# Attention scores from 64 rows of one head instead of a zero-padded pair, with units of one parity

**Trace summary.** The page is one execution under the profiler, slowest core; times in us unless marked ns, Lnnn a source line. Parts: engine busy times, 40 slices in busy tenths (PEclk is TensorE's granted clock), DMA queues, the critical chain, the costliest instruction groups (busy, mean ns, idle before and its releaser), DMA issues.

```text
span 221.2 us, 4377 instructions; the slowest of 8 cores (217.1 to 221.2 us)
## 1 busy us (share of the span) xinstructions
PE 186.1 (84%) x1657; PEld 148.2 (67%) x1657; DVE 144.0 (65%) x444; ACT 109.5 (50%) x251; POOL 67.3 (30%) x91
## 2 busy tenths in 40 slices
PE   7977885599858999999999999999995687798661
PEld 5764652367535678999998999999994336355340
DVE  3225789448794378975447784758356675878973
ACT  2013861368217562235442334444878447898062
POOL 8801499703526600117310010000002611343111
PEclk9998899979996999999999999999999666999997
DMA  5999302201400400001100000000000000000001
GB/s 86 302 311 341 126 11 84 52 0 47 138 20 36 145 0 0 4 0 42 56 0 3 0 3 1 1 3 0 3 0 0 3 0 0 0 3 4 1 0 47
DMA packets 4853, 10.37 MB, mean 47 GB/s; under 512 B 608, under 2 KB 2016, under 8 KB 4704
## 3 DMA queue, kind: packets, MB, share of 16 engines
q1 hardware_dynamic: 4832, 10.09, 15.3%
HBM read 9.82 MB, written 0.26 MB: 46 GB/s over the span
## 4 chain that ended last, share of the span: by engine, by line
PE 59%; DVE 12%; POOL 9%; ACT 8%; DMA 4%; issue 3%; SPq 2%; POOLq 0%; DVEq 0%; ACTq 0%
PE bank L949 12%; PE bank L926 7%; PE bank L927 7%; PE bank L928 7%; DMA x_in<-in_L_attn_x 4%; PE bank L688 3%; PE bank L816 3%; PE bank L708 3%; DVE probs L1407 2%; PE bank L765 2%; POOL hidden L480 2%; POOL silu_g L474 2%; PE bank L833 1%; ACT w_down L594 1%; PE bank L777 1%
## 5 line engine op out<-in xcount | busy, mean ns | idle before, releaser
L639 ACT ACTIVATE silu_g<-bank 128x256 f32<-128x256 f32 x64 | 24.5, 386 | 41.1 <-PE bank L928 38.7
L926 PE MATMUL bank<-tt_hi,gu_hi 128*128 128x256 f32 x128 | 39.5, 308 | 0.5 <-DVE hidden L1361 0.5
L1361 DVE TENSOR_TENSOR hidden<-silu_g,bank 128x256 f32<-128x256 f32 x64 | 26.0, 417 | 20.8 <-ACT silu_g L639 20.6
L927 PE MATMUL bank<-tt_lo,gu_hi 128*128 128x256 f32 x128 | 35.8, 279 | 0.0
L928 PE MATMUL bank<-tt_hi,gu_lo 128*128 128x256 f32 x128 | 35.7, 279 | 0.0
L949 PE MATMUL bank<-w_down,hidden 128*128 128x128 f32 x256 | 34.4, 276 | 0.2
L949 PEld LDWEIGHTS bank<-w_down,hidden 128*128 128x128 f32 x256 | 31.4, 191 | 0.8 <-issue 0.5
L443 POOL TENSOR_SCALAR_AFFINE_SELECT probs<-probs 128x256 f32<-128x256 f32 (+1 forms) x24 | 13.1, 553 | 59.8 <-DVE probs L1407 59.8
L495 POOL TENSOR_TENSOR gu_lo<-ratio,gu_hi 128x512 fp32r<-128x512 f32 x16 | 20.4, 1288 | 25.5 <-ACT gu_hi L646 25.3
L926 PEld LDWEIGHTS bank<-tt_hi,gu_hi 128*128 128x128 f32 x128 | 24.2, 189 | 1.7 <-issue 1.2
L927 PEld LDWEIGHTS bank<-tt_lo,gu_hi 128*128 128x128 f32 x128 | 24.2, 189 | 0.2
(11 more groups left out here) (246 smaller groups left out, 378.6 us busy)
## 6 DMA issues: line engine op xcount, KB each, us to landing
ratio<-in_gu SPq DMA_DIRECT2D x16, 256.0 KB, 2.8
w_down<-in_L_ffn_down_proj SPq DMA_DIRECT2D x1, 2048.0 KB, 17.7
probs<-in_wd SPq DMA_DIRECT2D x3, 512.0 KB, 7.2
late<-in_late SPq DMA_DIRECT2D x1, 679.5 KB, 11.1
ratio<-in_wmod_b SPq DMA_DIRECT2D x1, 640.0 KB, 12.8
x_in<-in_L_attn_x SPq DMA_DIRECT2D x2, 128.0 KB, 8.2
out<-x_a SPq DMA_DIRECT2D x2, 128.0 KB, 1.9
ratio<-in_wmod_a SPq DMA_DIRECT2D x1, 128.0 KB, 6.7
```

What stands on the lines that cost most here:

```text
L639: act.activation(silu_g[:, c % 2, :], GU[i][c % len(GU[i])][:, 0:T], ACT.Silu).then_inc(silu_done.of(i), 1)
L926: pe.matmul(dst, gu_hi[:, n, c, :], tt_hi[i][:, :], start=True, stop=False, skip_group_check=True)
L927: pe.matmul(dst, gu_hi[:, n, c, :], tt_lo[i][:, :], start=False, stop=False, skip_group_check=True)
L1361: dve.tensor_tensor(hidden[:, (i * NCH + c) % HIDDEN, :], silu_g[:, c % 2, :], GU[i][c % len(GU[i])][:, T:2 * T], ALU.mult).then_inc(hidde ...
```

**Starting point.**

| | before |
|---|---|
| time, median of 3 (lowest to highest) | 222.57 us (222.08 to 223.43) |
| profiled execution, time | 222.93 us |
| its span on the slowest core | 221.2 us |
| PE busy | 186.1 us (84%) |
| DVE busy | 144.0 us (65%) |
| ACT busy | 109.5 us (50%) |
| POOL busy | 67.3 us (30%) |
| chain that ended last | PE 59%, DVE 12%, POOL 9%, ACT 8% |

**Reference program.**

```python
x = x + ga * _L0_attn_ref(layernorm(x) * (1 + ca) + sa, ...)   # softmax(q k^T / sqrt(8)) v, rotary on half of q, k
x = x + gb * _L0_ffn_ref(layernorm(x) * (1 + cb) + sb, ...)    # 8 experts of 512, best 2 of them
x = x + ga * _L1_attn_ref(...)  # num = 0.5 * (1 + s * rsqrt(1 + s*s)), s = scores + alibi; out = num / sum(num) @ v
x = x + gb * _L1_ffn_ref(...)   # 128x128 product and the best of 4 low-rank ones
```

**Modification.** q keeps its two heads above one another as k does: it is copied once, in 128 partitions, and not cleared. A score product takes the 64 rows of its head in both operands, one product per head. A unit holds heads of one parity (all from the upper or all from the lower 64 rows), and units come in sixes of eight heads: pair units 0 and 1, four-head units 2 and 3, pair units 4 and 5. The value products therefore wait for the first 4 and the first 6 units of six where they waited for the first 3 and the first 6, and the second group between the score units stands before unit 8 where it stood before unit 9. The row maxima of layer 0 are ordered likewise. The order strings are untouched.

```diff
-        q_t = each("q_t", [P, NPAIR, 2, T], BF16)
+        q_t = each("q_t", [P, NPAIR, T], BF16)
+        half_rows = [slice(ROWS * j, ROWS * (j + 1)) for j in range(2)]
...
-                heads, cols = (2, 256) if u % 3 < 2 else (4, 128)
+                heads = 4 if u % 6 in (2, 3) else 2
...
-                pool.memset(q_t[i][:, :, :, :].bitcast(F32), 0.0)
...
+                own = half_rows[u % 2]
                 for j in range(2):
-                    last = pe.matmul(k3[:, j, :], q[:, u, j, P:T], k[:, u, :], start=False,
+                    g = u // 2 * 2 + j
+                    last = pe.matmul(k3[:, j, :], q[own, g, P:T], k[own, g, :], start=False,
                                      stop=j == 1, skip_group_check=True)
...
-            if r < 2:
-                p = 2 * g + r
-                q3 = dst[:, :].rearrange("p (h q) -> p h q", h=2)
...
-                last = pe.matmul(dst[:, :], k[:, p, 0:P], q[:, p, :, :].rearrange("p h q -> p (h q)"),
-                                 start=n == 1, stop=n == 1, skip_group_check=True)
...
-                for j in range(2):
-                    last = pe.matmul(q4[:, 2 * j:2 * j + 2, :], k[:, 2 * g + j, P:T],
-                                     q[:, 2 * g + j, :, P:T], start=n == 1, stop=n == 1,
-                                     skip_group_check=True)
...
+            pairs, keys, first, heads = (
+                (range(4 * eight, 4 * eight + 4), slice(P, T), P, 4) if r in (2, 3) else
+                (range(4 * eight + r // 2, 4 * eight + r // 2 + 2), slice(0, P), 0, 2))
+            to = dst[:, :].rearrange("p (h q) -> p h q", h=heads)
...
+            for j, p in enumerate(pairs):
+                last = pe.matmul(to[:, j, :], k[own, p, keys], q[own, p, first:T], start=n == 1 and j == 0,
+                                 stop=n == 1 and j == heads - 1, skip_group_check=True)
...
         def pe_values(pe, i, n, g):
 
+            eight, late_half = divmod(g, 2)
+            needed = 6 * eight + (4, 6)[late_half]
             if n == 0:
-                pe.wait_ge(*probs_ready[0](i, 3 * g + 3))
+                pe.wait_ge(*probs_ready[0](i, needed))
...
-                pe.wait_ge(*probs_ready[1](i, 3 * g + 3))
+                pe.wait_ge(*probs_ready[1](i, needed))
...
             for u in range(NU):
-                if u in (6, 9):
+                if u in (6, 8):
                     yield
-                    pe_values(pe, i, 1, u // 3 - 2)
+                    pe_values(pe, i, 1, u // 2 - 3)
...
-                for j in range(2):
-                    rows = slice(ROWS * j, ROWS * (j + 1))
-                    last = dve.tensor_copy(q_t[i][rows, :, j, t * P:(t + 1) * P], src_q[rows, :, :])
-                last.then_inc(q_spread[n].of(i), 1)
+                dve.tensor_copy(q_t[i][:, :, t * P:(t + 1) * P], src_q).then_inc(q_spread[n].of(i), 1)
```

More of the change, by code:

```diff
@@ L736, in pe_maximum @@
                           start=True, stop=False, skip_group_check=True)
+                own = half_rows[u % 2]
                 for j in range(4):
-                    g = 2 * (u - 8) + j // 2
-                    last = pe.matmul(k4[:, j, :], q[:, g, j % 2, 0:P], k[:, g, 0:P], start=False,
+                    g = (u - 8) // 2 * 4 + j
+                    last = pe.matmul(k4[:, j, :], q[own, g, 0:P], k[own, g, 0:P], start=False,
                                      stop=j == 3, skip_group_check=True)
@@ L743, in pe_score @@
         def pe_score(pe, i, n, u):
-            g, r = divmod(u, 3)
+            eight, r = divmod(u, 6)
+            own = half_rows[r % 2]
             dst, ring = score_bank(i, n, u), len(RINGS[i][n])
@@ L758, in pe_score @@
                     pe.wait_ge(*scaled(i, u - 2))
-            if r < 2:
-                p = 2 * g + r
-                q3 = dst[:, :].rearrange("p (h q) -> p h q", h=2)
-                if n == 0:
-                    pe.matmul(q3[:, :, 0:P], identb[:, :], maskb[:, 1:2, :].to_broadcast([P, 2, P]),
-                              start=True, stop=False, skip_group_check=True)
-                last = pe.matmul(dst[:, :], k[:, p, 0:P], q[:, p, :, :].rearrange("p h q -> p (h q)"),
-                                 start=n == 1, stop=n == 1, skip_group_check=True)
-                if n == 0:
-                    for j in range(2):
[L769 to L775, removed]
-                for j in range(2):
-                    last = pe.matmul(q4[:, 2 * j:2 * j + 2, :], k[:, 2 * g + j, P:T],
-                                     q[:, 2 * g + j, :, P:T], start=n == 1, stop=n == 1,
-                                     skip_group_check=True)
[L780 to L783, removed]
@@ new lines, in pe_score @@
+            pairs, keys, first, heads = (
+                (range(4 * eight, 4 * eight + 4), slice(P, T), P, 4) if r in (2, 3) else
+                (range(4 * eight + r // 2, 4 * eight + r // 2 + 2), slice(0, P), 0, 2))
+            to = dst[:, :].rearrange("p (h q) -> p h q", h=heads)
+            if n == 0:
+                pe.matmul(to[:, :, 0:P], identb[:, :], maskb[:, 1:2, :].to_broadcast([P, heads, P]),
+                          start=True, stop=False, skip_group_check=True)
+            for j, p in enumerate(pairs):
+                last = pe.matmul(to[:, j, :], k[own, p, keys], q[own, p, first:T], start=n == 1 and j == 0,
+                                 stop=n == 1 and j == heads - 1, skip_group_check=True)
@@ L784, in pe_score @@
+            if n == 0:
+                for j, p in enumerate(pairs):
+                    h = 2 * p + r % 2
+                    last = pe.matmul(to[:, j, :], selb[:, h:h + 1].to_broadcast([P, P]), max_t[i][:, first:T],
+                                     start=False, stop=j == heads - 1, skip_group_check=True)
             last.then_inc(score_done[n].of(i), 1)
         def pe_values(pe, i, n, g):
+            eight, late_half = divmod(g, 2)
+            needed = 6 * eight + (4, 6)[late_half]
@@ L811, in pe_values @@
                                   start=t == 0, stop=False, skip_group_check=True)
-                pe.wait_ge(*probs_ready[1](i, 3 * g + 3))
+                pe.wait_ge(*probs_ready[1](i, needed))
             for j in range(4):
-                u = 3 * g + j // 2
                 to = slice(VW * j, VW * j + D + 1)
-                pe.matmul(half[to, :], v_aug[i][:, 0, 4 * g + j, :],
-                          probs[i][:, u % RING, (j % 2) * T:(j % 2 + 1) * T],
+                u, place = 4 * late_half + j % 2, 2 * late_half + j // 2
+                pe.matmul(half[to, :], v_aug[i][:, 0, 4 * g + j, :], probs[i][:, u, (j // 2) * T:(j // 2 + 1) * T],
                           start=n == 0, stop=False, skip_group_check=True)
                 last = pe.matmul(half[to, P:T], v_aug[i][:, 1, 4 * g + j, :],
-                                 probs[i][:, (3 * g + 2) % RING, j * P:(j + 1) * P],
+                                 probs[i][:, 2 + j % 2, place * P:(place + 1) * P],
                                  start=False, stop=True, skip_group_check=True)
@@ L871, in pe_a @@
             for u in range(NU):
-                if u in (6, 9):
+                if u in (6, 8):
                     yield
-                    pe_values(pe, i, 0, u // 3 - 2)
+                    pe_values(pe, i, 0, u // 2 - 3)
                 yield
@@ L1250, in dve_a @@
                 if u < 8:
-                    dst, heads = negmax[i][:, 1, 2 * u:2 * u + 2], 2
-                else:
-                    dst, heads = negmax[i][:, 0, 4 * (u - 8):4 * (u - 7)], 4
+                    h = u // 2 * 4 + u % 2
+                    dst, heads = negmax[i][:, 1, h:h + 3:2], 2
+                else:
+                    h = (u - 8) // 2 * 8 + u % 2
+                    dst, heads = negmax[i][:, 0, h:h + 7:2], 4
                 dve.tensor_reduce(dst, score_bank(i, 0, u)[:, :].rearrange("p (h k) -> p h k", h=heads),
```

**Estimate beforehand.** The prediction took PE to bound the expert products, engines taking turns layer 0's attention, and a cross-engine chain of waits the tail. It summed 222.6 - 0.7 - 0.8 + 2.2 + 0.6 = 223.9 us, range 221.4 to 226.4.

**Outcome.** The kernel now needs 8.2% more time.

| | before | after |
|---|---|---|
| time, median | 222.82 us (222.08 to 223.43, 4 runs) | 241.57 us (240.71 to 244.23, 4 runs) |
| ratio | | 1.082, interval 1.077 to 1.087 |
| profiled execution, its time | 222.93 us | 240.71 us |
| span on the slowest core | 221.2 us | 238.7 us |
| PE busy | 186.1 us | 203.7 us |

The kernel became 18.8 us slower.

A forecast was written before the change was run, and what follows sets the result against it.

The forecast's parts named there:

- counted nothing for PE: All score products: half-row products stream as many columns as before, so PE's own time was taken as unchanged, 0 us.
- the first layer's attention: Layer 0, placed at 44 to 80 us, with PE, DVE and ACT taking turns; 0.7 us gain counted in batch 1.
- The wait of the value products: Tail, layer 1: batch 0's first value products wait for the fourth unit, delaying batch 1's layer norm transposes by 2.2 us.
- The fourth unit's mask: Tail, GpSimd: masking batch 0's fourth unit, now a wide one, from 174.81 us was priced at 0.64 us.
- the value and score products: Tail, PE: values at about 175.5 us, then score unit 6, before batch 1's transposes at about 176.5 us.
- The rival I had named: Tail: batch 1 has slack behind its transposes and freed DVE time comes through whole, 221.0 us; no separate chance given.
- The price of the second value group's new place: Tail: the second value group stands before score unit 8, not behind it; with the same in batch 1, 0.6 us lost.
- The copies: VectorE: eight of sixteen q copies removed, 688 ns each; gains of 0.7 us in layer 0 and 0.8 us in the tail.
- The clears: Start of the kernel: the removed memsets end before 10 us, ahead of work that waits for loads, so no gain.
- The chance of 0.35 for slower: Whole kernel: chance of 0.35 for slower by over 1%, against 0.55 for within 1% and 0.1 for faster by over 1%.

**Why the prediction was wrong.**

I forecast 223.9 us with a range up to 226.4; the kernel took 241.57 us, against 222.82 before.

**The main cause, which the prediction lacked: products of 64 rows among products of 128 rows. TensorE pays for each change between the two, and stayed longer at its lower clock.** The step that failed is that the prediction counted nothing for PE, because the half-row products stream as many columns. Columns were the wrong measure. (It also let the first layer's attention begin at 44 us, while its first unit stood at 28.56.) With the products back at 128 rows, and all else as changed, the kernel took 227.09 us: some 15 of the 18.8 us lost are the 64-row products. Most of them lie in layer 0, whose attention ended 10.8 us earlier in that kernel (the experts began at 80.3 us against 91.1). With 64 rows in layer 1 alone it took 229.54 us, 2.5 us more than with none.

**The changes: about half of layer 0's loss.** In layer 0 each unit mixes products of 128 rows, which add the mask and the row maxima, with score products of 64, so PE changes twice in each of 48 units. At the full clock a unit of two heads in the pass for the maxima went from 0.33 us to 0.54 us, about 0.105 us for each change; 96 of them are 10 us of PE, part of it in time that PE had free. With 128-row products and one tiny 64-row product of zeros added to each unit, PE changed as often, was at the lower clock for about as long (9.9 us against 8.9), and the experts began at 85.9 us: 5.6 us of the 10.8. With the changed kernel's own 64-row products put next to each other, the kernel took 233.40 us, 8 us less; it makes 68 changes in layer 0 and not 96, and products of the two halves overlap besides, so that its gain is not that of the changes alone. The Trainium skill, page TensorEngine Tiling (Array Packing), section Tiling Modes, states that changing the tiling mode, and not just the tile, drains the TensorE. By that rule, the traces agree: the cost is there at 128 to 64 rows and back, 0.105 us each, and it is not there when PE goes from the upper to the lower 64 rows.

**The clock, also not in the sum: most of the other half.** In the changed kernel PE spent 23.8 us of the stretch from 24 us to the experts at 1.2 GHz (median of the cores), where it had spent 9.4. On one core it ran there from 39.8 to 53.2 us and was busy for 13.13 of these 13.4 us; in the 3.6 us ahead of them it had been busy for 2.12. The cores of the changed kernel show the price: the three that spent only 12 to 14 us at 1.2 GHz began the experts at 85.6 to 87.5 us, and the five that spent 23.9 us at 90.7 to 93.6. The longer time at the lower clock needs both the 64-row products and the many changes: with as many changes but real products of 128 rows it was 9.9 us, and with the same 64-row products and fewer changes 13.3 us. Why the clock stayed low is open.

**The wait of the value products: right place, size too small.** I forecast that the first value products of batch 0 in layer 1 would wait for a fourth unit, scaled behind batch 1's normalization, and push batch 1's transposes back by 2.2 us. They were pushed by 4.2 us. Two terms were short. The fourth unit's mask took 1.63 us where I had put 0.64; in the kernel before, the mask in this very place, half as wide, had taken 1.40 us, and I had priced it like one elsewhere. And the value and score products took 1.97 us where I had about 1.0: PE had been idle for 7.65 us, and the granted clock was 0.50 while they ran. That the wait is the cause was shown by a move of the unit ahead of the normalization, with 128-row products: the transposes came 3.0 us earlier. The rival I had named, that batch 1 has slack behind them, is not settled: 2.1 of the 3.0 us stayed by the marks of one execution each, and 1.4 us by the kernels' times (225.68 against 227.09 us), whose intervals overlap.

**The price of the second value group's new place, 0.6 us: not seen.** With 128-row products and the new order, the stretch behind the transposes took 45.0 us, 1.1 less than before the change.

**The copies: right on the engine, no gain seen in the time.** VectorE's q copies went from 16 to 8, 688 to 692 ns each, as forecast, and its busy time from 144.0 to 138.0 us. I counted 1.5 us of gain. The changed kernel with clears and double copies put back took 241.55 us, the same as without; it is one run, and could hide about 1 us. That PE had become what layer 0 waited for would explain it, and was not tested. The clears were rightly counted as nothing: POOL's busy time fell by 3.7 us, and the first maximum of layer 0 came at 27.1 to 31.9 us against 27.5 to 30.3.

**The range and the chances.** The range was built from the terms I had, all in the waits, and gave no room to an instruction form that no row of the trace before had priced. The chance of 0.35 for slower rested on the wait alone, and the wait and order together came to only some 3 to 4 us (227.09 us, ratio 1.014), so that it was slower for a reason that the forecast did not hold.

**What to carry to other kernels.**

Before splitting a product by rows, look at what stands beside it on TensorE: among products of 128 rows each 64-row group costs two changes, here 0.21 us a group, as much as the 0.21 us that its 512 columns stream. Keep the zero-padded operand (227.09 us here), or put the 64-row products of both halves side by side, into different banks, where they also run at the same time (233.40 us here, with 68 changes left). And when an order string stays while a wait asks for a later unit, follow that unit through the other engines' order, price it by the row that stood in its new place, and price what follows a long idle time of PE at the lower clock.

**What was unexpected of the hardware.**

- Products in the upper and in the lower 64 rows, next to each other, overlapped fully: four of 256 columns took the 0.33 us of two. The Trainium skill, page TensorEngine Tiling (Array Packing), section Tiling Modes, says that different tiles can load weights and multiply in parallel; the timeline agrees.
- Adding a product of 64 rows and 8 columns to a unit cost as much as giving its real products 64 rows: such a unit took 0.54 us, with its 512 columns in 128-row products, against 0.33 without.
- TensorE was granted 0.50 of its clock from 39.8 to 53.2 us on one core although it was busy for 13.13 of the 13.4 us; before the change the lower clock had lasted from 42.5 to 45.7 us there. A busy engine alone did not bring the full clock back.
- GpSimd's masks of the same shape differ in length. In the kernel before, one of 256 columns took 0.41 us while VectorE scaled a unit out of a PSUM bank, and another 1.40 us while VectorE scaled units with both inputs in SBUF; after the change one of 512 columns took 1.63 us beside such scaling and 0.64 us elsewhere. On the slowest core of either kernel every lengthened mask stood beside VectorE work with two inputs in SBUF. This was seen and not tested.
